# Last row's value product and mask in two halves, with a new order of engines and fillers, in an eight-core early-fusion kernel

### Which function is being tuned?

```python
scores = jnp.einsum('bnesd,bntd->bnest', q, k) * d ** 0.5 + causal
att = jax.nn.softmax(scores, axis=-1)
qkv = jnp.einsum('bnest,bntd->bnesd', att, v)
qkv = jnp.where(pad[:, :, None], 0.0, qkv)
out = jnp.transpose(qkv, (0, 1, 3, 2, 4)).reshape(b, nh, s, ne * d)
gs = jax.nn.softmax(jnp.einsum('bnsf,nef->bnse', out, gate_w) + gate_b[None, :, None, :], axis=-1)
mixed = jnp.einsum('bnsed,bnse->bnsd', out.reshape(b, nh, s, ne, d), gs)
resid = sx[jnp.arange(nh), jnp.arange(nh)]
hn = layernorm(mixed + resid, ln_g, ln_b)
f_n = jnp.transpose(hn, (0, 2, 1, 3)).reshape(b, s, h)
fx = f_n.reshape(b, s, nh, d)
pm = fx == 0
hx = jax.nn.relu(jnp.where(pm, 0.0, fx @ fc1_w.T + fc1_b))
hx = layernorm(jnp.where(pm, 0.0, hx @ fc2_w.T + fc2_b) + fx, fnorm_g, fnorm_b)
fout = hx.reshape(b, s, h)
fg = jax.nn.softmax(fout @ fgate_w.T, axis=-1)
return (fout.reshape(b, s, nh, d) * fg[..., None]).reshape(b, s, h)
```

### What was edited?

The value product of row 3 now waits for all exponents of the row, and goes in two halves of columns, each of four matmuls, into bank 4 and bank 1. VectorE masks each half by itself, and `turn_out` waits for the second half only ahead of its third of four products. The other rows keep their form. `turn_out` of row 3 moves from behind steps 17 to 19 of TensorE's program to a place ahead of step 16's and 18's.

Beside it, almost every step of the schedule table gets a new number, a few row steps trade places on each engine, and fillers are redistributed: at the start 18 for 9, `attended` 8 for 5, `norm2` 3 for 0, `parts` 8 for 3, `text_norm` 5 for 3, `text_norm2` none for 5, ahead of `pass1` five for seven, `tail` none for 3; behind the steps of the tile groups 13 for 21, with 2 for 9 behind `second` of group 2, none for 3 behind `center2` of group 3, none for 3 behind `first` of group 1, and 8 for 2 behind `turn1` of group 1. The tables add up to 71 fillers, against 67 before.

```diff
+LAST_BANKS = (4, 1)
 C2_BANKS = (5, 3, 7, 5)
 C_PLAN = {
...
-    "turn1": (17.407, 20.964, 21.524, 26.909),
-    "fxT": (19.133, 20.921, 21.494, 26.194),
+    "turn1": (19.07, 20.961, 24.111, 26.915),
+    "fxT": (19.133, 18.03, 24.09, 27.127),
...
-    "first": (18.066, 21.113, 24.153, 27.66),
+    "first": (19.103, 21.179, 26.263, 27.693),
...
-    "second": (20.68, 21.53, 26.933, 27.693),
+    "second": (20.68, 24.114, 26.933, 27.696),
...
-    "center2": (24.117, 24.159, 26.966, 28.736),
+    "center2": (24.147, 26.909, 27.66, 28.736),
...
-C_WARM = {('turn1', 0): 4, ('first', 1): 3, ('second', 2): 9, ('turn1', 1): 2, ('center2', 3): 3}
+C_WARM = {('turn1', 0): 3, ('turn1', 1): 8, ('second', 2): 2}
-FILL1 = {(0, 1): 6, (2, 0): 1}
+FILL1 = {(0, 0): 2, (1, 1): 2, (2, 0): 1}
-WARM = {'text_norm': 3, 'text_norm2': 5, 'inputs': 9, 'text_keys': 2, 'token_norm': 0, 'token_queries': 2, 'probs': 0, 'ones': 2, 'token_probs': 1, 'attended': 5, 'norm2': 0, 'heads': 2, 'parts': 3, 'shared_token_probs': 2, 'tail': 3, 'maxima': 0}
+WARM = {'text_norm': 5, 'text_norm2': 0, 'inputs': 18, 'text_keys': 1, 'token_norm': 1, 'token_queries': 2, 'probs': 2, 'ones': 2, 'token_probs': 0, 'attended': 8, 'norm2': 3, 'heads': 2, 'parts': 8, 'shared_token_probs': 0, 'tail': 0, 'maxima': 1}
...
# VectorE, mask_out
+                if b == B - 1:
+                    for h in range(2):
+                        dve.wait_ge(s_av, B + h)
+                        dve.tensor_tensor(u_sb[b % 2][:, h * HALF:(h + 1) * HALF].rearrange("p (t o) -> p t o", o=2),
+                                          banks[LAST_BANKS[h]][:, h * HALF:(h + 1) * HALF].rearrange("p (t o) -> p t o", o=2),
+                                          nz[:, ROW_ORDER[b], 0:MAIN].unsqueeze(2).broadcast_to([P, MAIN, 2]), ALU.mult).then_inc(s_uc, 1)
+                    return
...
# TensorE, weigh_b and turn_out
+                if b == B - 1:
+                    pe.wait_ge(s_mev, B)
+                    pe.wait_ge(s_ex, NH * B)
+                    for h in range(2):
+                        cols = slice(h * HALF, (h + 1) * HALF)
+                        for n in range(NH):
+                            mm = pe.matmul(banks[LAST_BANKS[h]][HP * n:HP * (n + 1), cols], va[:, b, n, :], pT[b % 2][:, n, cols], start=True, stop=True)
+                        mm.then_inc(s_av, 1)
+                    return
...
+                    if not tails and b == B - 1 and e == NE // 2:
+                        pe.wait_ge(s_uc, B + 1)
...
# TensorE, last_row
                 turn_out(ROW_TILES[2])
+                weigh_b(3)
+                token_part(17)
+                token_part(19)
+                turn_out(ROW_TILES[3])
                 token_part(16)
-                weigh_b(3)
-                token_part(19)
-                token_part(17)
                 token_part(18)
-                turn_out(ROW_TILES[3])
```

More of the change, by code:

```diff
@@ L95 @@
-    "nonzero": (18.003, 21.059, 21.146, 26.817),
-    "first": (18.066, 21.113, 24.153, 27.66),
-    "hidden": (18.06, 21.086, 26.17, 26.939),
-    "second": (20.68, 21.53, 26.933, 27.693),
-    "masked": (20.927, 24.087, 26.227, 27.005),
-    "center2": (24.117, 24.159, 26.966, 28.736),
[L101 to L105, removed]
@@ L106 @@
-    "hexp": (26.96, 28.706, 28.797, 28.803),
-    "result": (26.883, 27.672, 28.773, 28.797),
-    "send": (26.23, 26.912, 28.676, 28.8)}
-C_WARM = {('turn1', 0): 4, ('first', 1): 3, ('second', 2): 9, ('turn1', 1): 2, ('center2', 3): 3}
+    "gates": (11.976, 15.994, 17.41, 18.103),
+    "gexp": (13.967, 16.0, 17.383, 20.963),
+    "mix": (15.97, 17.41, 18.027, 20.96),
+    "square1": (15.976, 19.07, 20.924, 21.086),
+    "var1": (15.97, 17.437, 20.924, 21.143),
+    "deviation1": (16.03, 20.71, 20.964, 26.26),
@@ new lines @@
+    "norm1": (17.407, 18.063, 21.083, 26.197),
+    "turn1": (19.07, 20.961, 24.111, 26.915),
+    "fxT": (19.133, 18.03, 24.09, 27.127),
+    "nonzero": (19.103, 20.927, 21.209, 26.23),
+    "first": (19.103, 21.179, 26.263, 27.693),
+    "hidden": (18.06, 21.086, 26.194, 26.939),
+    "second": (20.68, 24.114, 26.933, 27.696),
+    "masked": (18.106, 24.117, 26.227, 27.005),
+    "center2": (24.147, 26.909, 27.66, 28.736),
+    "square2": (24.126, 26.82, 27.663, 28.773),
+    "var2": (24.144, 26.23, 26.936, 28.767),
@@ L111 @@
+    "deviation2": (26.82, 26.883, 26.945, 27.63),
+    "head_gates": (26.2, 26.96, 27.157, 28.797),
+    "affine": (26.88, 26.972, 27.603, 27.669),
+    "hexp": (26.96, 28.767, 28.797, 28.803),
+    "result": (26.883, 27.633, 28.773, 28.797),
+    "send": (24.126, 26.942, 26.191, 28.8)}
+C_WARM = {('turn1', 0): 3, ('turn1', 1): 8, ('second', 2): 2}
 GT = max(b - a for a, b in C_TILES)
 CGROUPS = len(C_TILES)
-FILL1 = {(0, 1): 6, (2, 0): 1}
+FILL1 = {(0, 0): 2, (1, 1): 2, (2, 0): 1}
 FILL2 = {}
-WARM = {'text_norm': 3, 'text_norm2': 5, 'inputs': 9, 'text_keys': 2, 'token_norm': 0, 'token_queries': 2, 'probs': 0, 'ones': 2, 'token_probs': 1, 'attended': 5, 'norm2': 0, 'heads': 2, 'parts': 3, 'shared_token_probs': 2, 'tail': 3, 'maxima': 0}
+WARM = {'text_norm': 5, 'text_norm2': 0, 'inputs': 18, 'text_keys': 1, 'token_norm': 1, 'token_queries': 2, 'probs': 2, 'ones': 2, 'token_probs': 0, 'attended': 8, 'norm2': 3, 'heads': 2, 'parts': 8, 'shared_token_probs': 0, 'tail': 0, 'maxima': 1}
@@ L675, in _ @@
             send_maxima(1)
+            rs2(1)
             rs_tok2(1)
-            rs2(1)
             send_maxima(2)
@@ L785, in _ @@
             turned(0)
+            square1(1)
             z_out(0)
-            square1(1)
             v_out(0)
@@ L908, in row1 @@
             def row1():
+                tail_probs(0)
                 tail_queries(1)
-                tail_probs(0)
                 exp_main(0, 0)
+                exp_main(0, 1)
                 m_out(1)
-                exp_main(0, 1)
+                exp_main(0, 2)
                 tok_square2(1)
                 square2(1)
-                exp_main(0, 2)
                 exp_tail(1)
@@ L922, in row2 @@
             def row2():
+                tail_probs(1)
                 exp_main(1, 0)
-                tail_probs(1)
                 turned2(1)
@@ L932, in row2 @@
                 exp_main(1, 2)
-                tile_out(0)
                 tail_queries(3)
                 exp_main(1, 3)
+                tile_out(0)
             def row3():
@@ L940, in row3 @@
                 exp_main(2, 0)
+                tail_probs(3)
                 exp_main(2, 1)
-                token_part(12)
-                tail_probs(3)
+                token_part(13)
                 exp_main(2, 2)
                 m_out(3)
-                token_part(13)
+                exp_main(2, 3)
                 tile_out(1)
-                exp_main(2, 3)
                 tile_out(TAIL_TILE)
                 token_part(14)
+                token_part(12)
                 token_part(15)
@@ L955, in last_row @@
                 exp_main(3, 0)
+                token_part(16)
                 exp_main(3, 1)
-                token_part(16)
+                exp_main(3, 2)
                 exp_main(3, 3)
-                exp_main(3, 2)
                 tile_out(ROW_TILES[2])
                 token_part(19)
+                token_part(17)
                 tile_out(ROW_TILES[3])
-                token_part(17)
                 token_part(18)
@@ L971, in _ @@
             split(0)
+            exps(1)
             split(1)
-            exps(1)
+            split(2)
             values_out()
-            split(2)
+            probs_turned4(1)
+            probs_turned(1)
             tok_probs(1)
-            probs_turned(1)
-            probs_turned4(1)
             split(3)
@@ L1170, in _ @@
             variance1(0)
+            tok_center()
             norm1(0)
-            tok_center()
             tok_variance()
@@ L1176, in _ @@
             tok_keys()
+            variance1(1)
             tok_queries()
-            variance1(1)
             maxima(0)
             norm1(1)
+            tok_max(0)
             tok_values()
-            tok_max(0)
             dve.wait_ge(s_k64_rest, 16)
@@ L1194, in _ @@
             variance2(0)
+            tok_center2(0)
             residual_weights()
-            tok_center2(0)
+            tok_variance2(0)
             ffn_tables()
-            tok_variance2(0)
             norm2(0)
@@ L1408, in row1 @@
                 row_max(1, 1)
+                mask_tail(0)
                 row_max(1, 2)
                 split_max(1)
-                mask_tail(0)
                 tok_h1(1)
+                tok_center2(1)
                 center2(1)
-                tok_center2(1)
                 tail_max(1)
+                variance2(1)
                 tok_variance2(1)
-                variance2(1)
             def row2():
@@ L1422, in row2 @@
                 norm2(1)
+                row_max(2, 1)
+                mask_tail(1)
+                tok_norm2(1)
                 mask_out(0)
-                tok_norm2(1)
```

(68 more changed lines are left out.)

### What did one profiled run look like?

One profiled execution on the slowest core, in us unless ns is written; L12 is line 12 of the kernel. 1 busy time (PEld: TensorE's weight loads), 2 busy tenths in 40 slices (PEclk: granted clock), 3 DMA queues, 4 the chain that ended last, 5 costly groups with the idle time before them and its releaser, 6 DMA issues.

```text
span 102.6 us, 1796 instructions; the slowest of 8 cores (96.3 to 102.6 us)
## 1 busy us (share of the span) xinstructions
PE 87.9 (86%) x601; PEld 49.8 (49%) x601; DVE 64.1 (62%) x232; ACT 39.4 (38%) x115; POOL 34.0 (33%) x68
## 2 busy tenths in 40 slices
PE   5987899998699997959895999999979799999600
PEld 2361565674366764727452467464254444734200
DVE  5834928658204634795994663967999993441862
ACT  0507244502435477122374367177462411120310
POOL 7204203003205779942035002000402333560960
PEclk9995559999957999985999999999999975557995
DMA  1866700000001575424231000000000000000010
GB/s 19 240 191 98 276 0 0 6 0 3 0 0 30 135 104 124 91 69 113 71 81 47 8 0 8 0 6 0 0 0 0 3 0 0 0 0 13 0 27 13
DMA packets 6810, 4.55 MB, mean 44 GB/s; under 512 B 2220, under 2 KB 6505, under 8 KB 6802
## 3 DMA queue, kind: packets, MB, share of 16 engines
q1 hardware_dynamic: 5554, 3.39, 14.2%
q10 hardware_dynamic: 576, 0.62, 2.1%
q0 software_dynamic: 672, 0.44, 1.9%
HBM read 2.11 MB, written 0.14 MB: 22 GB/s over the span
## 4 chain that ended last, share of the span: by engine, by line
PE 54%; DVE 18%; DMA 12%; issue 4%; SPq 3%; POOL 3%; ACT 3%; DVEq 0%; POOLq 0%
PE bank L1495 10%; DMA tokw_sb<-in_tokw 5%; DMA qstack<-parts 4%; DMA qstack<-mpartsT 3%; PE bank L1728 3%; PE bank L1781 3%; PE bank L1752 3%; PE bank L1795 2%; PE bank L1758 2%; PE bank L1857 2%; PE bank L1560 2%; POOL rs L607 2%; SPq L552 2%; PE bank L1732 2%; PE bank L1880 2%
## 5 line engine op out<-in xcount | busy, mean ns | idle before, releaser
L1495 PE MATMUL bank<-idle 128*128 128x512 bf16 x67 | 23.3, 482 | 1.2 <-DVE idle L990 1.2
L607 POOL TENSOR_TENSOR rs<-var,half_neg 128x4 f32<-128x4 f32 (+1 forms) x8 | 9.4, 1170 | 24.3 <-DVE var L1318 18.7
L1495 PEld LDWEIGHTS bank<-idle 128*128 128x128 bf16 x67 | 6.7, 114 | 9.3 <-issue 5.2
L851 ACT ACTIVATE pT<-bank 128x512 f32<-128x512 f32 x16 | 9.2, 588 | 4.9 <-PE bank L1758 4.6
L639 POOL DMA_DIRECT2D kstack<-parts x16 | 8.4, 530 | 5.3 <-ACT parts L808 5.3
L607 POOL TENSOR_TENSOR rstd<-var,half_neg 128x4 f32<-128x4 f32 x4 | 4.1, 1016 | 16.2 <-DVE var L1013 9.8
L1217 DVE TENSOR_REDUCE mx<-bank 128x4 f32<-128x512 f32 (+1 forms) x12 | 7.9, 681 | 1.8 <-PE bank L1732 1.7
L1752 PE MATMUL bank<-masks_sb 128*128 128x512 bf16 x16 | 6.1, 383 | 1.0 <-DMA qstack<-mpartsT 1.0
L1205 DVE TENSOR_TENSOR rest<-bank,parts 128x396 f32<-128x396 f32 x4 | 2.3, 567 | 6.9 <-ACT parts L808 6.9
L664 POOL DMA_DIRECT2D qstack<-mpartsT x3 | 1.8, 614 | 13.8 <-ACT mpartsT L844 13.8
L1758 PE MATMUL bank<-qstack,kstack 99*128 99x512 bf16 (+1 forms) x16 | 6.1, 383 | 0.0
(11 more groups left out here) (248 smaller groups left out, 190.2 us busy)
## 6 DMA issues: line engine op xcount, KB each, us to landing
qstack<-parts SPq DMA_DIRECT2D x22, 66.0 KB, 2.8
k<-in_c SPq DMA_DIRECT2D x1, 522.5 KB
masks_f<-in_masks SPq DMA_DIRECT2D x1, 264.0 KB, 4.5
kstack<-parts POOLq DMA_DIRECT2D x16, 16.5 KB, 3.5
text<-in_txt ACTq DMA_DIRECT2D x2, 128.0 KB, 5.4
tokw_sb<-in_tokw ACTq DMA_DIRECT2D x1, 224.0 KB, 3.8
tokw_sb<-in_tokw SPq DMA_DIRECT2D x1, 192.0 KB, 5.2
kA<-in_ca SPq DMA_DIRECT2D x1, 136.0 KB, 5.7
```

The costliest lines, as they stand in the source:

```text
L607: return pool.tensor_tensor(rs, var, half_neg[0:rows, 0:n], ALU.pow)
L851: act.activation(pT[b % 2][:, n, :], banks[2 + n % 2][:, :], ACT.Exp).then_inc(s_ex, 1)
L1495: pe.matmul(bank[:, :], idle[:, 0:P], idle[:], start=True, stop=True)
```

### How long did it take before?

| | |
|---|---|
| time, median of 3 | 103.61 us (103.08 to 105.18) |
| the profiled execution | 104.48 us |
| its span, the slowest core (core 1) | 102.6 us |
| spans of cores 0 to 7 | 101.1, 102.6, 99.4, 101.6, 100.7, 96.3, 98.9, 98.3 us |
| mean granted TensorE clock of cores 0 to 7 | 0.955, 0.872, 0.902, 0.954, 0.904, 0.936, 0.917, 0.931 |
| fillers (line 1495) | 67 matmuls, 23.3 us of TensorE |

### What was expected?

It took three stretches to carry the sum, with TensorE the chain near the end: -2.8 + 0.6 + 0.8 - 0.7 + 0.5 + 0.2 = -1.4 us, taken to -2.1 us for a kept-up clock; 101.5 us, range 99.3 to 104.2.

### What happened to the run time?

Run time went down by 4.1%.

| | before | after |
|---|---|---|
| time, median | 104.27 us (103.08 to 105.18) | 98.94 us (98.54 to 99.84) |
| profiled execution, slowest core's span | 102.6 us | 97.2 us |
| spans of the eight cores | 96.3 to 102.6 us | 94.9 to 97.2 us |
| fillers | 67, 23.3 us | 71, 21.3 us |

The ratio is 0.959, 95% interval 0.947 to 0.970: 4.1% faster, where 2.0% was forecast. The first reading of before, 103.61 us, became 104.27 us with one run more. On the 103.61 us from which the forecast started, the ratio gives 99.3 us, the lower edge of the forecast range. Slower executions, by one die at a lower clock or by over 1.5% in all, are left out of every ratio, which leaves three experiments with one execution and no interval, and the traces of four (the order alone, the last row in one piece, the two moves, the order with the shorter tail) are of such slower ones.

The account below looks back on a forecast made before the run.

Parts of the forecast that it names:

- The tail: Tile groups near the end: seven fillers gone -2.8 us, fillers moved in group 1 +0.6, half clock +0.8.
- The counter-term: Last small matmuls near the end: with fewer fillers they may run at half clock, five groups a half longer, +0.8 us.
- A further -0.7 us: Near the end: denser work ahead may keep the clock up and undo the cold term, taking -1.4 to -2.1 us.
- The last row: Row 3's value product, mask and projection: halves hide 0.3 us, the earlier place saves 0.6 us; -0.7 us with some loss.
- The start and the front: Opening: nine more fillers delay the token matmuls about 1.3 us, a clock staying up from 8 to 15 us returns most; +0.5 us.
- The middle: Middle of the kernel: further fillers added and those taken out there, put at +0.2 us.

Follow-up runs that it names:

- the order alone: The changed kernel with the three filler tables of the kernel before; 101.21 us by one execution, ratio to before 0.977.
- the last row in one piece: The changed kernel with row 3's value product and mask in one piece instead of halves; 98.37 us, ratio to before 0.947 (0.939 to 0.955).
- the two moves: The kernel before with two value products moved earlier in TensorE's program alone; 105.19 us in the median of four, 103.21 us in the one execution compared.
- the order with the shorter tail: The changed kernel with before's filler tables, but 2 fillers for 9 behind group 2's second layer; 101.86 us, one execution compared at 100.47 us, ratio 0.977.

### Why the prediction had the direction and half the size

The main cause of the measured 4.1% is twofold. The new order, with before's fillers, took the stretch between row 0's maxima and row 2's value product from 26.0 to 23.9 us in the median of the cores, and the kernel to 101.21 us by one execution, for 103.57 us (0.977). The new fillers, in the old order, took 1.8 us from the tail and 1.4 us from the stretch ahead of the first score pass, for 0.9 us more at the start, and the kernel to 0.981 (0.977 to 0.985). The product of the two ratios is 0.958, for 0.959 measured, but as the first is a single execution and the lowest of five, so close a fit may be chance; that both parts are there rests on the stretches. The prediction, -2.1 us or 2.0%, had the direction by the tail, and put the order of the rows at nothing.

- **The tail, net -1.4 us forecast (-2.8 for seven fillers that go behind the second layer of tile group 2, +0.6 for those moved, +0.8 for half clock behind them): right as a sum.** With the seven fillers alone taken out the kernel was at 0.985 (0.975 to 0.996), and the stretch from the last output projection to the last result fell from 19.03 to 16.94 us in the median of the cores: -2.1 us, where -2.8 and +0.8 make -2.0. With all the new fillers in the old order it was 17.24 us, so those moved cost 0.3 us, half of what was forecast; in the change it was 17.62 us, so the new order cost 0.4 us there, which was not in the sum. That the total came out at -1.4 us is in part luck. The counter-term had the right reason: behind two fillers a pair of small products took 0.71 us for 0.45 us. Its size was worked out wrongly, as five groups of 0.39 us, a half longer, are 1.0 us and not 0.8.
- **A further -0.7 us, because the denser work ahead might keep the clock up at the end: wrong.** In the change the granted clock was half on all eight cores from 82.9 to 84.8 us on to the end, and the small products there took 0.62 to 0.64 us a pair on the slowest one, where one had taken 0.39 us before. This step turned -1.4 into the forecast -2.1 us, and brought it nearer to the measured time for a reason that did not hold.
- **The last row, -0.7 us forecast: mis-sized, and the reason was wrong.** The term was for masking the value product in two halves, and for projecting it earlier. The stretch from value product to output projection fell by 0.2 us, and not through the halves: with the last row in one piece it was as short (2.23 us), with the halves but the old fillers as long as ever (2.46 us), with the old row and the new fillers short (2.24 us). The 0.2 us is the one filler fewer between them. The mask is hidden behind a turn, the fillers and a first layer, which TensorE has to run in either form. The gap of 0.6 us between mask and projection, which the prediction took for a gain of the earlier place, was those instructions, and they stayed ahead of it. Ahead of this stretch, from row 2's value product to row 3's, another 0.1 us went.
- **The start and the front, +0.5 us forecast: wrong side.** The delay was as forecast (+1.3 us; 1.1 us in the median). What it gives back was far undersized: from the first turn to the first score pass 29.23 us became 26.95 us, 1.4 us of it with the fillers alone and the other 0.9 us only with the new order beside them. With nine opening fillers put back in the changed kernel some cores stayed at half clock up to 20 us (PEclk 0.50, beside 1.00 on a core of the same execution) and the last core's first score pass came 2.2 us later than in the change, though the opening fillers took 3.6 to 4.0 us there and 5.6 to 6.6 us in the change. The time in full did not settle what the opening nine are worth by themselves: the kernel was at 0.957 (0.941 to 0.973) without them, 0.959 (0.947 to 0.970) with them.
- **The middle, +0.2 us forecast: the step that failed.** The prediction looked at the filler counts there and at no step of the order. In the trace of before TensorE had its value products of the shared tokens behind the turn of the maxima and core 1 ran them and the next score pass at half rate; in the change they come ahead of it, at full rate. The stretch from the turn of row 0's maxima to row 2's value product fell from 26.0 to 23.8 us. Timelines of core 1, TensorE, before:

```profile
45.53 0.31 PE L1767 MATMUL bank<-masks_sb,mparts 128*24 128x128 bf16 x2 [1.08 <-DVE mparts L1229]
...
46.10 1.05 PE L1597 MATMUL bank<-v_all,k_pT 128*16 128x65 f32 x8
47.08 0.61 PE L1728 MATMUL bank<-kstack,qstack 96*128 96x64 bf16 x8
...
50.06 0.39 PE L1752 MATMUL bank<-masks_sb 128*128 128x512 bf16 x1
...
55.78 0.38 PE L1752 MATMUL bank<-masks_sb 128*128 128x512 bf16 x1 [1.03 <-DMA qstack<-mpartsT]
...
56.30 1.07 PE L1781 MATMUL bank<-pT,va 128*32 128x512 f32 x8
```

and after:

```profile
43.33 0.52 PE L1605 MATMUL bank<-v_all,k_pT 128*16 128x65 f32 x6
...
45.37 0.28 PE L1775 MATMUL bank<-masks_sb,mparts 128*24 128x128 bf16 x2 [1.34 <-DVE mparts L1230]
45.58 0.41 PE L1736 MATMUL bank<-kstack,qstack 96*128 96x64 bf16 x8
...
49.08 0.39 PE L1760 MATMUL bank<-masks_sb 128*128 128x512 bf16 x1 [0.70 <-DMA qstack<-mpartsT]
...
53.28 1.16 PE L1798 MATMUL bank<-pT,va 128*32 128x512 f32 x8
```

The wait for the second row's maxima (1.03 us) is gone, one of 0.70 us for the first row's has come in its place, and the score pass takes 0.41 us for 0.61 us. On the two cores of before whose clock stayed full there, the stretch from the maxima's turn to row 2's value product was 24.8 us (25.6 to 26.6 us on the other six), so 1.0 us of the 2.2 us is the order at equal clock and the rest is the clock. The clock there went with the order and not with the fillers: the new fillers in the old order left it at 0.88 to 0.94 on all eight cores and the stretch at 26.1 us, the new order with the old fillers had it at 1.00 on five cores and the change on seven. What in the order keeps it up is not shown. Which moves bring the 1.0 us is not shown: two of them on TensorE alone (the shared tokens' value product ahead of the turn of the maxima, row 0's value product ahead of the first exponent pass of row 1) brought nothing (25.77 us for 26.02, and 25.1 us for 24.8 at full clock), since ScalarE's program was not in the same order and TensorE waited 1.0 us for it. That the moves have to be made on all engines together is argued from that wait, and was not tried move by move.

- **Terms read from one core.** The prediction took every term from the profiled core 1. The time is that of the slowest of eight cores. Before, their spans lay between 96.3 and 102.6 us, after, between 94.9 and 97.2 us. The fastest core gained 1.4 us, the median of the eight 5.1 us and the slowest 5.4 us: most of the gain is that the other cores come near to the fastest, and terms read from one core could not show that.

### What carries over to other kernels?

Where the time is that of the slowest of several cores, read each stretch on all of them and ask first why the same program spreads, as what one core reaches the others may reach too. Fillers ahead of the first work cost their length at once, and are worth trying where the stretch behind them spreads with the clock; here nine more evened the cores out, while their gain in the kernel's time stayed inside the noise. On a late path fillers can cost more than they give: the seven here took more than the full clock behind them saved, and without them the kernel was at 0.985. Before a copy is split to hide it, look whether the engine behind it was waiting for it, or was just busy with what its program has in between.

### What did the runs show of the hardware?

The same opening led to different clocks on different cores of one execution: with nine opening fillers in the changed kernel, core 4 was at full clock (2.4 GHz) from 12 us and core 5 at half (1.2 GHz) up to 20 us (24 matmuls against 11 between 12 and 16 us), after openings that differ by less than 0.5 us in their length (4.02 and 3.59 us). With 18 fillers all eight cores of the change ran the stretch from 8 to 20 us at full clock (granted clock 1.00 on each). That is no guarantee: with the same 18 in the old order one core of eight fell to 0.86 there. The Trainium skill, "TensorE: Matmul & The Clock Gate", Part 1, says that the throttled state is the default, that activity releases it, and that the window in which activity is counted runs free of the kernel's start, so that the point of release varies. The cores here agree in that the clock rose at different times on cores with the same program (12 us on core 4, after 20 us on core 5); no run here shows the window itself.

The column of the granted clock can be wrong. Core 3 of the kernel before, PEclk is the third number from the end:

```profile
8.00:12.00 4.00, 2.95 (x12) 1.37 (x12) 1.77 (x7) 2.25 (x5) 1.03 (x1) 1.00 0.81 192
```

and in the same stretch of the same core

```profile
9.00 1.46 PE L1495 MATMUL bank<-idle 128*128 128x512 bf16 x3
```

Three fillers take 0.81 us at full clock (core 1 of the changed kernel, at 74.66 us) and 1.46 us here, so the clock was half while the column says 1.00. The same goes for the first microseconds of both kernels: the column starts at full on every core, while the nine opening fillers of this core took 4.02 us, where nine took 2.12 us at full clock (core 5 of the kernel before, in the tail). The Trainium skill, "TensorE: Matmul & The Clock Gate", Part 1, warns that the trace's clock events have been seen to be unreliable, and this case agrees. Here the length of a filler, always the same work, was the surer reading.
